# Cross-attention and FFN on eight cores: x normalised on ScalarE, a new order of loads, and new step lists for every engine

**Profiler page.** One profiled execution on the slowest core, in us unless ns is written; L12 is line 12 of the kernel. 1 busy time (PEld: TensorE's weight loads), 2 busy tenths in 40 slices (PEclk: granted clock), 3 DMA queues, 4 the chain that ended last, 5 costly groups with the idle time before them and its releaser, 6 DMA issues.

```text
span 108.5 us, 1856 instructions; the slowest of 8 cores (106.7 to 108.5 us)
## 1 busy us (share of the span) xinstructions
PE 100.2 (92%) x744; PEld 78.1 (72%) x744; DVE 59.6 (55%) x103; ACT 44.3 (41%) x58; POOL 55.5 (51%) x39
## 2 busy tenths in 40 slices
PE   4997699599999999999999599999999999999991
PEld 4996598499998976998767345865778886464470
DVE  0215676942207704983387666897765676746131
ACT  4320846783740574298902980069320004031000
POOL 4006499999988445379998999940000020200000
PEclk9999999999999999999999859999999999999999
DMA  2999999999997624233770598000000000002222
GB/s 77 199 274 287 349 323 315 337 344 338 325 299 233 205 69 148 59 140 119 190 275 2 140 379 248 11 0 0 6 0 0 0 0 0 0 0 99 100 97 97
DMA packets 5944, 16.51 MB, mean 152 GB/s; under 512 B 560, under 2 KB 1072, under 8 KB 5936
## 3 DMA queue, kind: packets, MB, share of 16 engines
q1 hardware_dynamic: 4896, 14.29, 41.3%
q0 software_dynamic: 1040, 2.10, 6.4%
HBM read 14.29 MB, written 1.05 MB: 141 GB/s over the span
## 4 chain that ended last, share of the span: by engine, by line
PE 75%; DMA 8%; POOL 5%; DVE 4%; SPq 2%; ACT 2%; issue 2%
PE s_all L734 12%; PE bank_a L636 11%; PE bank_b L703 10%; PE bank_a L703 10%; PE bank_b L636 10%; DMA raw<-kvx 8%; PE bank_y L684 5%; PE s_all L654 5%; POOL kvx_s L266 4%; PE bank_d L687 2%; DVE xn L446 2%; PE s_all L670 2%; SPq L290 2%; PE s_all L611 1%; PE s_all L600 1%
## 5 line engine op out<-in xcount | busy, mean ns | idle before, releaser
L266 POOL TENSOR_TENSOR wq_s<-raw,wq_s 128x1024 fp32r<-128x1024 f32 x8 | 19.1, 2398 | 7.7 <-ACT wq_s L345 7.7
L266 POOL TENSOR_TENSOR wo_s<-raw,wo_s 128x1024 fp32r<-128x1024 f32 x7 | 16.5, 2384 | 0.0
L467 DVE TRANSPOSE_TENSOR_REDUCE block_max<-s_all 128x32 f32<-128x1024 f32 x8 | 9.5, 1223 | 9.6 <-PE s_all L654 9.6
L316 POOL TENSOR_TENSOR rstd<-ve,minus_half 128x1 f32<-128x1 f32 x4 | 2.9, 734 | 22.4 <-DVE ve L436 22.4
L266 POOL TENSOR_TENSOR kvx_s<-raw,kvx_s 128x768 fp32r<-128x768 f32 x5 | 10.1, 2035 | 7.4 <-ACT kvx_s L345 7.3
L734 PE MATMUL s_all<-ffn_s,xnt 128*128 128x512 f16 (+1 forms) x64 | 13.5, 366 | 0.0
L636 PE MATMUL bank_b<-xt,wq_s 128*128 128x256 f32 x96 | 13.4, 288 | 0.0
L636 PE MATMUL bank_a<-xt,wq_s 128*128 128x256 f32 x96 | 13.2, 287 | 0.0
L636 PEld LDWEIGHTS bank_a<-xt,wq_s 128*128 128x128 f32 x96 | 12.0, 191 | 1.3 <-issue 1.3
L703 PE MATMUL bank_a<-wo_s,y_s 128*128 128x512 f32 x48 | 12.9, 403 | 0.0
L636 PEld LDWEIGHTS bank_b<-xt,wq_s 128*128 128x128 f32 x96 | 12.1, 191 | 1.0 <-issue 1.0
(11 more groups left out here) (82 smaller groups left out, 139.1 us busy)
## 6 DMA issues: line engine op xcount, KB each, us to landing
raw<-wq SPq DMA_DIRECT2D x8, 512.0 KB, 8.3
raw<-wo SPq DMA_DIRECT2D x8, 512.0 KB, 4.5
raw<-kvx SPq DMA_DIRECT2D x7, 384.0 KB, 9.3
ffn_s<-ffn_w POOLq DMA_DIRECT2D x1, 2048.0 KB, 9.8
x_s<-x SPq DMA_DIRECT2D x2, 512.0 KB, 8.6
out<-x_s SPq DMA_DIRECT2D x3, 256.0 KB, 2.1
bo_s<-bo SPq DMA_DIRECT2D x1, 512.0 KB, 5.8
raw<-kvx SPq DMA_DIRECT2D x1, 256.0 KB, 3.3
```

The costliest lines, as they stand in the source:

```text
L266: engine.tensor_tensor(raw_part(i, LO), raw_whole(i), raw_part(i, HI).bitcast(F32), ALU.subtract).then_inc(done, 1)
L316: pool.tensor_tensor(rstd[i % NB][:, :], ve[:, :], minus_half[:, :], ALU.pow).then_inc(ln_rstd, 1)
L467: dve.tensor_reduce(block_max[:, 2 * h:2 * h + 2, HI, :], s_all[:, 2 * h:2 * h + 2, :].rearrange("p u (c s) -> p u c s", s=HD), AX, ALU.ma ...
```

**Old kernel.**

- measured: 111.29 us (110.85 to 111.57)
- profiled execution, its own time: 110.26 us
- span of its slowest core (core 7): 108.5 us; the other cores 106.7 to 107.5
- granted TensorE clock, core 7 and core 2: 0.984 and 0.983; the others 0.998 to 1.000
- busy: PE 100.2 (92%), DVE 59.6, POOL 55.5, ACT 44.3 us

**Reference program.**

```python
x = x + xattn(layernorm(x), ctx, ctx)      # per batch: 128 rows x 1024
x = x + ffn(layernorm(x))
# xattn: Q = x@Wq+bq (1024x1024), K = ctx@Wk+bk, V = ctx@Wv+bv (1024x256)
#        32 query heads of 32 share 8 kv heads; w = softmax(QK/sqrt(32)); y = w@V
#        return y@Wo + bo (1024x1024)
# ffn:   scale * (concat[x[:819], -4*x[819:]] @ kernel), kernel 1024x1024 of 0 and 1
```

**Change tried.** ScalarE normalises x (`activation` with a scale and a bias) in place of VectorE; VectorE makes the bias, minus mean times rstd, in a small instruction. Row 0 of x is the second load. Some chunks of Wo are loaded among those of Wq. The low parts are dealt anew: GpSimd makes 13 of the 25 (20 before), VectorE 12 (5 before). On TensorE the kv step of chunk 0 is divided so that the first transposes of x come before its values, there are 43 warming transposes (36 before), and `attend` of unit 0 stands directly ahead of the scores of unit 1; `q_head`, `project` and `transpose_x2` pieces are cut and placed otherwise. The lines after a marked cut are unchanged in kind: names in the dispatch, and the tail of VectorE's list.

```diff
...
 RAW_CHUNKS = (
-    [("kvx", 0, 0, KVX_CUT), ("kvx", 0, KVX_CUT, KVX)] + [("kvx", k, 0, KVX) for k in range(1, KC)]
-    + [("wq", m) for m in range(J * G)] + [("wo", m) for m in range(J * G)]
+    ("kvx", 0, 0, KVX_CUT), ("kvx", 0, KVX_CUT, KVX), ("kvx", 1, 0, KVX), ("kvx", 2, 0, KVX),
+    ("kvx", 3, 0, KVX), ("kvx", 4, 0, KVX), ("kvx", 5, 0, KVX), ("kvx", 6, 0, KVX), ("kvx", 7, 0, KVX),
+    ("wq", 0), ("wq", 1), ("wq", 2), ("wo", 0), ("wq", 3), ("wq", 4), ("wo", 1), ("wo", 2), ("wq", 5),
+    ("wq", 6), ("wo", 3), ("wq", 7), ("wo", 4), ("wo", 5), ("wo", 6), ("wo", 7),
 )
...
-N_WARM = 20
+N_WARM = 19
...
 LOADS = (
-    ("raw", 0), ("raw", 1), ("raw", 2), ("x", 0), ("raw", 3), ("raw", 4), ("raw", 5), ("x", 1), ("raw", 6),
-    ("raw", 7), ("raw", 8), ("raw", 9), ("raw", 10), ("raw", 11), ("raw", 12), ("raw", 13), ("const", 0),
-    ("raw", 14), ("raw", 15), ("raw", 16), ("raw", 17), ("raw", 18), ("raw", 19), ("raw", 20), ("raw", 21),
-    ("raw", 22), ("raw", 23), ("raw", 24), ("bo", 0),
+    ("raw", 0), ("x", 0), ("raw", 1), ("raw", 2), ("raw", 3), ("raw", 4), ("x", 1), ("raw", 5), ("raw", 6),
+    ("raw", 7), ("raw", 8), ("const", 0), ("raw", 9), ("raw", 10), ("raw", 11), ("raw", 12), ("raw", 13),
+    ("raw", 14), ("raw", 15), ("raw", 16), ("raw", 17), ("raw", 18), ("raw", 19), ("bo", 0), ("raw", 20),
+    ("raw", 21), ("raw", 22), ("raw", 23), ("raw", 24),
 )
 
 POOL_STEPS = (
-    ("split_lo", 2), ("inv_std", 0), ("split_lo", 4), ("split_lo", 5), ("inv_std", 1), ("split_lo", 7),
-    ("split_lo", 8), ("split_lo", 9), ("split_lo", 10), ("split_lo", 11), ("split_lo", 12), ("split_lo", 13),
-    ("split_lo", 14), ("split_lo", 15), ("split_lo", 16), ("split_lo", 17), ("split_lo", 18), ("split_lo", 19),
-    ("split_lo", 20), ("load_ffn",), ("add_bo", 0), ("add_bo", 1), ("split_lo", 21), ("split_lo", 22),
-    ("split_lo", 23), ("inv_std", 2), ("inv_std", 3),
+    ("inv_std", 0), ("split_lo", 1), ("split_lo", 4), ("inv_std", 1), ("split_lo", 6), ("split_lo", 8),
+    ("split_lo", 12), ("split_lo", 14), ("split_lo", 15), ("split_lo", 16), ("split_lo", 18), ("add_bo", 0),
+    ("split_lo", 19), ("load_ffn",), ("add_bo", 1), ("split_lo", 22), ("split_lo", 23), ("split_lo", 24),
+    ("inv_std", 2), ("inv_std", 3),
 )
...
 ACT_STEPS = (
-    ("split_hi", 0), ("split_hi", 1), ("split_hi", 2), ("split_hi", 3), ("split_hi", 4), ("split_hi", 5),
-    ("xt_out", 0, 0), ("split_hi", 6), ("split_hi", 7), ("xt_out", 0, 1), ("split_hi", 8), ("split_hi", 9),
-    ("xt_out", 1, 0), ("split_hi", 10), ("xt_out", 1, 1), ("split_hi", 11), ("k_out", 0), ("k_out", 1),
-    ("split_hi", 12), ("q_out", 0), ("q_out", 1), ("split_hi", 13), ("split_hi", 14), ("q_out", 2),
-    ("exps", 0, 0), ("exps", 0, 1), ("q_out", 3), ("split_hi", 15), ("q_out", 4), ("split_hi", 16),
-    ("split_hi", 17), ("split_hi", 18), ("q_out", 5), ("y_out", 0), ("exps", 1, 0), ("exps", 1, 1),
-    ("q_out", 6), ("split_hi", 19), ("split_hi", 20), ("q_out", 7), ("exps", 2, 0), ("exps", 2, 1),
-    ("y_out", 1), ("split_hi", 21), ("split_hi", 22), ("split_hi", 23), ("y_out", 2), ("split_hi", 24),
-    ("exps", 3, 0), ("exps", 3, 1), ("scale_ffn",), ("y_out", 3), ("x2t_out", 0, 0), ("x2t_out", 0, 1),
+    ("split_hi", 0), ("split_hi", 1), ("x_norm", 0), ("split_hi", 2), ("split_hi", 3), ("split_hi", 4),
+    ("xt_out", 0, 0), ("xt_out", 0, 1), ("split_hi", 5), ("split_hi", 6), ("x_norm", 1), ("split_hi", 7),
+    ("split_hi", 8), ("xt_out", 1, 0), ("xt_out", 1, 1), ("split_hi", 9), ("split_hi", 10), ("k_out", 0),
+    ("split_hi", 11), ("split_hi", 12), ("k_out", 1), ("q_out", 0), ("split_hi", 13), ("q_out", 1),
+    ("split_hi", 14), ("split_hi", 15), ("split_hi", 16), ("q_out", 2), ("split_hi", 17), ("exps", 0, 0),
+    ("exps", 0, 1), ("q_out", 3), ("split_hi", 18), ("split_hi", 19), ("split_hi", 20), ("split_hi", 21),
+    ("q_out", 4), ("q_out", 5), ("exps", 1, 0), ("exps", 1, 1), ("y_out", 0), ("split_hi", 22), ("q_out", 6),
+    ("split_hi", 23), ("exps", 2, 0), ("exps", 2, 1), ("q_out", 7), ("y_out", 1), ("y_out", 2), ("exps", 3, 0),
+    ("exps", 3, 1), ("split_hi", 24), ("scale_ffn",), ("y_out", 3), ("x2t_out", 0, 0), ("x2t_out", 0, 1),
     ("x2t_out", 1, 0), ("x2t_out", 1, 1),
 )
...
 DVE_STEPS = (
-    ("split_lo", 0), ("split_lo", 1), ("x_stats", 0), ("split_lo", 3), ("x_norm", 0), ("make_masks",),
-    ("x_stats", 1), ("split_lo", 6), ("x_norm", 1), ("xt_out", 0, 0), ("xt_out", 0, 1), ("xt_out", 1, 0),
-    ("xt_out", 1, 1), ("v_out", 0), ("v_out", 1), ("key_max", 0, 0), ("key_max", 0, 1), ("spread_max", 0),
-    ("totals", 0), ("inverse", 0), ("key_max", 1, 0), ("key_max", 1, 1), ("y_norm", 0), ("spread_max", 1),
...
+    ("split_lo", 0), ("x_stats", 0), ("x_shift", 0), ("split_lo", 2), ("split_lo", 3), ("x_stats", 1),
+    ("split_lo", 5), ("x_shift", 1), ("xt_out", 0, 0), ("xt_out", 0, 1), ("split_lo", 7), ("xt_out", 1, 0),
+    ("xt_out", 1, 1), ("split_lo", 9), ("v_out", 0), ("split_lo", 10), ("make_masks",), ("split_lo", 11),
+    ("v_out", 1), ("split_lo", 13), ("make_scale",), ("key_max", 0, 0), ("key_max", 0, 1), ("spread_max", 0),
+    ("split_lo", 17), ("totals", 0), ("key_max", 1, 0), ("key_max", 1, 1), ("spread_max", 1), ("inverse", 0),
+    ("y_norm", 0), ("split_lo", 20), ("y_lo", 0), ("key_max", 2, 0), ("key_max", 2, 1), ("totals", 1),
+    ("spread_max", 2), ("inverse", 1), ("y_norm", 1), ("split_lo", 21), ("y_lo", 1), ("key_max", 3, 0),
...
 PE_STEPS = (
-    ("kv_chunk", 0), ("keep_warm", 16), ("kv_chunk", 1), ("kv_chunk", 2),
-    ("transpose_x", 0, 0), ("transpose_x", 0, 1), ("kv_chunk", 3), ("kv_chunk", 4), ("kv_chunk", 5),
-    ("transpose_x", 1, 0), ("transpose_x", 1, 1), ("kv_chunk", 6), ("kv_chunk", 7), ("q_head", 0, 0, 8),
-    ("q_head", 1, 0, 8), ("q_head", 2, 0, 2), ("scores", 0), ("q_head", 2, 2, 8), ("q_head", 3, 0, 2),
-    ("turn_max", 0), ("q_head", 3, 2, 7), ("add_max", 0), ("q_head", 3, 7, 8), ("q_head", 4, 0, 3),
-    ("attend", 0, 0), ("attend", 0, 1), ("q_head", 4, 3, 4), ("scores", 1), ("q_head", 4, 4, 8),
-    ("q_head", 5, 0, 6), ("turn_max", 1), ("q_head", 5, 6, 8), ("q_head", 6, 0, 3), ("add_max", 1),
-    ("q_head", 6, 3, 8), ("q_head", 7, 0, 1), ("scores", 2), ("q_head", 7, 1, 3), ("attend", 1, 0),
-    ("attend", 1, 1), ("q_head", 7, 3, 4), ("project", 0, 0, 1), ("turn_max", 2), ("q_head", 7, 4, 8),
-    ("add_max", 2), ("project", 0, 1, 2), ("scores", 3), ("attend", 2, 0), ("project", 0, 2, 3),
-    ("attend", 2, 1), ("project", 0, 3, 4), ("project", 1, 0, 3), ("turn_max", 3), ("project", 1, 3, 4),
+    ("kv_keys", 0), ("keep_warm", 24), ("transpose_x", 0, 0), ("transpose_x", 0, 1), ("kv_values", 0),
+    ("kv_chunk", 1), ("kv_chunk", 2), ("kv_chunk", 3), ("kv_chunk", 4), ("transpose_x", 1, 0),
+    ("transpose_x", 1, 1), ("kv_chunk", 5), ("kv_chunk", 6), ("kv_chunk", 7), ("q_head", 0, 0, 8),
+    ("q_head", 1, 0, 8), ("q_head", 2, 0, 3), ("scores", 0), ("q_head", 2, 3, 8), ("q_head", 3, 0, 3),
+    ("turn_max", 0), ("q_head", 3, 3, 8), ("add_max", 0), ("q_head", 4, 0, 3), ("attend", 0, 0),
+    ("attend", 0, 1), ("scores", 1), ("q_head", 4, 3, 8), ("q_head", 5, 0, 3), ("turn_max", 1),
+    ("q_head", 5, 3, 8), ("add_max", 1), ("q_head", 6, 0, 6), ("scores", 2), ("q_head", 6, 6, 8),
+    ("attend", 1, 0), ("attend", 1, 1), ("q_head", 7, 0, 2), ("turn_max", 2), ("q_head", 7, 2, 6),
+    ("add_max", 2), ("q_head", 7, 6, 8), ("project", 0, 0, 2), ("scores", 3), ("attend", 2, 0),
+    ("attend", 2, 1), ("project", 0, 2, 4), ("project", 1, 0, 1), ("turn_max", 3), ("project", 1, 1, 4),
     ("project", 2, 0, 2), ("add_max", 3), ("project", 2, 2, 4), ("attend", 3, 0), ("attend", 3, 1),
     ("project", 3, 0, 4), ("project", 4, 0, 4), ("project", 5, 0, 4), ("project", 6, 0, 4),
-    ("project", 7, 0, 2), ("transpose_x2", 0, 0), ("project", 7, 2, 3), ("transpose_x2", 0, 1),
-    ("project", 7, 3, 4), ("ffn", 0, 0, 0, 8), ("ffn", 0, 1, 0, 2),
-    ("transpose_x2", 1, 0), ("ffn", 0, 1, 2, 4), ("transpose_x2", 1, 1), ("ffn", 0, 1, 4, 8),
-    ("ffn", 1, 0, 0, 8), ("ffn", 1, 1, 0, 8), ("ffn", 1, 2, 0, 8),
+    ("project", 7, 0, 2), ("transpose_x2", 0, 0), ("transpose_x2", 0, 1), ("project", 7, 2, 4),
+    ("ffn", 0, 0, 0, 8), ("ffn", 0, 1, 0, 2), ("transpose_x2", 1, 0), ("transpose_x2", 1, 1),
+    ("ffn", 0, 1, 2, 8), ("ffn", 1, 0, 0, 8), ("ffn", 1, 1, 0, 8), ("ffn", 1, 2, 0, 8),
 )
...
+    shift = [buf(f"shift{i}", [P, 1], F32) for i in range(NB)]
...
             def split_hi(i):
                 act.wait_ge(raw_loaded[i % RAW], 16 * (i // RAW + 1))
-                if C_WQ <= i < C_WO and i - C_WQ >= WQN:
-                    act.wait_ge(q_done, i - C_WQ - WQN + 1)
-                if i == C_WO:
+                chunk = RAW_CHUNKS[i]
+                if chunk[0] == "wq" and chunk[1] >= WQN:
+                    act.wait_ge(q_done, chunk[1] - WQN + 1)
+                if chunk == ("wo", 0):
                     act.wait_ge(kv_done, J + NB)
```

(72 more changed lines are left out.)

**Predicted.** TensorE was taken to bound the kernel, busy in nearly all of every slice after the first 22 us. The terms: 111.3 - 1.6 - 1.0 + 0.6 = 109.3 us, range 107.3 to 111.7.

**Outcome.** Run time went up by 6.3%.

The changed kernel takes 117.45 us (median of 4 runs, 117.09 to 117.8), the kernel before, measured beside it, 111.07 us: ratio 1.0626, 95% interval 1.0547 to 1.0705. The forecast was 109.3 us. All times here are of executions in which no die was held at a lower clock; in some executions of these kernels, the kernel before among them, one die was, and they took 11 to 13 us longer. The profiled execution has a span of 115.3 us on its slowest core (core 5); the others take 112.9 to 115.3 us.

What follows compares the result with a forecast made beforehand.

Steps and rivals of the forecast that it cites:

- 2.6 us for these gains: Two gains on TensorE: first q head 1.6 us earlier, and 1.0 us less waiting of the scores for the exponentials.
- TensorE bounds the kernel and only its waits matter: After the first 22 us TensorE is nearly always busy; only ending its waits or starting q heads earlier saves time.
- the wait of 1.2 us of the scores for the exponentials goes: In the softmax chain, more matmuls (about 2.1 us) ahead of this wait cover the exponentials (1.9 us): 1.0 us won.
- the first q head starts 1.6 us earlier: At the kernel's start, ScalarE normalising and earlier x bring the first q head to about 23.7 from 25.4 us.
- more low parts on VectorE cost 1 to 1.2 us each: Seven more low parts on VectorE, two within the softmax chain; 0.6 us taken back for new waits of the attends.
- the other side: Late VectorE makes TensorE wait about a microsecond in three or four units, clock drops longer: 112.8 us; slower 0.12.

**Why the prediction was wrong.**

**The main cause.** The change put the low part of one Wo chunk, a subtraction with both inputs in SBUF, on VectorE between `y_norm` and `y_lo` of attention unit 1, at the moment when GpSimd starts three passes of about 2.35 us back to back (x plus bo, and two low parts). VectorE's pass did not end until 1.1 us after GpSimd paused, on every core: 8.92 to 8.94 us in place of 1.22. The sums over values of unit 2 need what stands behind it on VectorE, so TensorE waited 7.5 us, on every core, and then ran at half clock for another 2.7 to 5.9 us, by core. Making GpSimd wait until that one low part was done, with everything else of the change in place, took the time from 117.45 to 107.66 us, and moving the low part to GpSimd gave 108.03 us. The kernel before with that one low part on VectorE, in the same place, took 119.86 us.

**The sum, as measured.** The shut-out costs 9.8 us (117.45 against 107.66; the ratios to the kernel before, 1.0626 and 0.9742, give the same). Filling the wait with idle transposes, which kept the clock up, gave 115.05 us, so 2.4 us of the 9.8 are the clock behind the wait and 7.4 us the wait itself. The rest of the change is a gain: with GpSimd held back the kernel took 0.9742 of the kernel before (0.9667 to 0.9817), about 2.9 us less. 9.8 less 2.9 is 6.9 us; the change measured 6.4 more than the kernel before, in another set of executions. The forecast had 2.6 us for these gains. That it lies so near is in part luck, as one of its two terms came on some cores only (below), and how the 2.9 us divide was not measured. Starts on cores that ran at full clock throughout, except for the drop in the middle of the changed kernel (us; 104.1 is the profiled span of such a core, not the measured time):

| | before, core 1 | changed, core 5 | changed with GpSimd held back, core 3 |
|---|---|---|---|
| first q head | 24.96 | 25.03 | 23.76 |
| scores of unit 3 | 61.19 | 60.09 | 58.90 |
| first FFN matmul | 89.31 | 97.98 | 86.68 |
| span | 106.7 | 115.3 | 104.1 |

**Step by step.**

- That TensorE bounds the kernel and only its waits matter: held. From the first q head to the scores of unit 3 it goes from 36.2 to 35.1 us, and from there to the first FFN matmul from 28.1 to 27.8 with GpSimd held back.
- That the wait of 1.2 us of the scores for the exponentials goes, worth 1.0 us: held, with 1.2 us. It is in no core's list of waits after the change.
- That the first q head starts 1.6 us earlier, since ScalarE normalises x: right on some cores and absent on others. In the changed kernel it starts at 23.7 to 24.1 us on three cores and at 25.0 to 25.7 on five, against 24.8 to 25.8 before. The step took the x row 0 for early enough: the first transposes still waited 1.4 us for it on the best cores and 2.9 on the worst, so the seven more warming transposes did not cover the idle time. On the four cores where that wait was 2.5 us or more (1, 2, 4 and 7) the granted clock was then 0.50 for 3.4 us, between 11 and 16 us. And on core 5 the 128 x 1 instruction that makes the bias has two inputs in SBUF and took 1.85 us beside a GpSimd low part, 0.15 us on core 0 where none ran. As the slowest core sets the time, this term was worth less than forecast. (Its own numbers, 20.0, 2.04 and 1.5 us, also add up to 23.6 and not 23.7, so to 1.8 us and not 1.6.)
- That more low parts on VectorE cost 1 to 1.2 us each and together 0.6 us of new waits: this is the step that failed. In place of 0.6 us the new wait cost 9.8: 7.4 of idling and 2.4 of lower clock. The step took the length of the pass from places where GpSimd paused, and it did not lay GpSimd's list beside VectorE's. The warning was in the trace of before, and was even used in the forecast: normalising row 1 of x took 2.39 us on VectorE while GpSimd worked, where row 0 took 0.81 us. It was read as a gain from moving that pass away, and not as what would meet each pass that was moved to VectorE. GpSimd's unbroken stretch of passes from 60.1 to 71.8 us was in the same trace.
- That the other side, if it came, would be several small waits and a dip, 112.8 us: the mechanism named, a fuller VectorE that is late in the softmax chain and a clock that falls behind the wait, was the right kind. It came as one wait of 7.5 us and not as three or four of about 1 us, and so beyond the range.

The Trainium skill, page "SBUF — State Buffer", section "Who interferes with whom", has a VectorE instruction with two SBUF inputs contend with a GpSimd instruction that reads SBUF, and the one that loses fully blocked. The traces agree: 8.93 us beside GpSimd's passes and 1.22 us beside its DMA issue alone. The page also has issue order decide who blocks. By the starts on record, a low part of Wq on core 1 of the changed kernel went by that (the last section has it), and the one of chunk 21 did not: it started 0.9 us ahead of GpSimd's pass and was the one that waited, for three passes and not for one. There the measurement stands.

**What to carry to other kernels.**

Before a pass with two SBUF inputs is moved to VectorE, lay GpSimd's list beside it for that moment: its price can be its own length plus all that is left of GpSimd's unbroken stretch (it was on all eight cores here), and what stands behind it on VectorE pays too. If it must stay on VectorE and feeds a critical chain, let GpSimd wait for it (one wait took 117.45 us to 107.66 here), or put it behind the step of the chain in the list, where the stall would meet something with slack (the second wasn't tried). Price a wait of TensorE with the slow clock behind it: 7.5 us of idling cost 9.8 us.

**What the runs showed that was not expected.**

A low part that VectorE had to hold back ended 1.1 us after the end of a GpSimd pass. Which pass that was differs:

| run | VectorE's low part, start and length | its end | GpSimd pass before its end | difference |
|---|---|---|---|---|
| changed kernel, core 5, Wq | 26.83, 3.37 | 30.20 | 29.11, the only one beside it | 1.09 |
| changed kernel, core 5, Wq | 37.78, 2.91 | 40.69 | 39.60, the last of three in a row; the only one beside it | 1.09 |
| changed kernel, core 5, chunk 21 | 59.07, 8.93 | 68.00 | 66.91, the last of three in a row | 1.09 |
| the kernel before with chunk 21 on VectorE, core 0 | 62.83, 7.55 | 70.38 | 69.29, the last of four in a row, three of them beside it | 1.09 |
| the same kernel, core 3 | 63.45, 3.30 | 66.75 | 65.67, the second of four in a row | 1.08 |
| changed kernel, GpSimd pausing behind the x plus bo pass, core 2 | 59.59, 4.36 | 63.95 | 62.85, the only one beside it | 1.10 |

So VectorE is mostly not let in between two adjacent GpSimd passes, but it can be: with chunk 21 on VectorE in the kernel before, it was on one core of eight. There its pass began 0.12 us after GpSimd had begun its second x plus bo pass (63.45 against 63.33), on core 0 it was 0.47 us (62.83 against 62.36). Whether that decides, these runs do not tell.

A start ahead helps in one place and not in the other. For a low part of Wq on core 1 of the changed kernel it did: VectorE started 0.31 us ahead and took its usual time, and GpSimd's pass took 3.17 us in place of 2.40.

```profile
27.47 1.21 DVE L266 TENSOR_TENSOR wq_s<-raw,wq_s 128x1024 fp32r<-128x1024 f32 x1
```

```profile
27.78 3.17 POOL L266 TENSOR_TENSOR wo_s<-raw,wo_s 128x1024 fp32r<-128x1024 f32 x1 [4.58 <-ACT wo_s L346]
```

For chunk 21 it did not: the low part started 0.9 us before the record of GpSimd's x plus bo pass begins (59.07 against 59.97), and still ended last. There GpSimd was issuing the FFN weights when VectorE started, and the pass stood behind that issue with nothing to wait for. When GpSimd was made to wait behind the same issue, VectorE's low part took 1.22 us. Whether GpSimd claims its operands earlier than its record shows, or a started pass can be overtaken, these runs do not tell.

The normalising pass of the kernel before, with one tensor and two columns as inputs, got in between as well: it ended at 20.73 us while GpSimd's two splits ran on from 18.33 to 22.41. And the two low parts of Wq in the first rows of the table, 2.1 and 1.7 us too long, cost nothing, since TensorE was not waiting for them: the same shut-out has a price only where something urgent stands behind it.
